# Clearing the slot table ahead of the first group, and pixels ahead of text, on SyncE's queue

## The chip, the cores and the metric

The kernel runs on one core of one Trainium2 chip. The metric is the device time of one execution, in microseconds (us); the median of three executions of the kernel before is 951.33 us (951.22 to 953.52).

## The reference

Input is 32 images of 3x96x96 and 32 texts of 77 tokens by 256. The computation, in float32:

```
tok    = patches(x, 16x16) @ W.T + b                  # 36 patches per image
h      = concat(cls, tok) + pos_enc; h = concat(h, txt)  # 32 x 114 x 256
n1     = layernorm(h)
h      = h + n1 + causal_attention(n1, Wq, Wk, Wv) @ Wo  # 16 heads of 64
x2     = layernorm(h)
gates  = softmax(x2 @ router_w + router_b)            # 8 experts, the best 2 per token
         capacity 570 tokens per expert, later tokens are dropped
out    = h + sum over chosen experts of gate * (gelu(x2 @ w1 + b1) @ w2 + b2)
```

## The kernel before, in words

All instructions are written out; the five engines' programs run side by side and are ordered by semaphores alone.

**Attention.** The 32 images are treated in 8 groups (g = 0 to 7) of 4 images. `body(g)` has a loop of 16 pairs (n = 0 to 15, plus 3 rounds of draining). In each round TensorE (PE) computes scores (L1232), weighs the values of an earlier pair (L1252), transposes probabilities (L1241), and does one projection of Q or K (L380 to L382). VectorE (DVE) takes the scores with their maximum (L983), ScalarE (ACT) does the exponentials (L706), GpSimd (POOL) the normalisation (L573). The scores of pair n+1 wait for DVE's maximum of pair n (`max_done`), so PE can run only about one round ahead of DVE.

**Work for the next group, inside the loop.** At n = 3 PE transposes the embedded patches of group g+1 and DVE puts them into rows 0 to 35 of `hraw`. At n = 7 and 8 DVE takes the layer norm's statistics over `hraw` (L809); ahead of the first it waits for `text_in`, the semaphore of the text of group g+1, which a DMA writes into rows 37 to 113 of the same tile. At n = 10 ACT packs the pixels of group g+2 from `pix` into `tok` (`pack`, L645), after waiting for `pix_in`. At n = 10 and 11 DVE normalises into `xn`, and at n = 13 PE transposes `xn`.

**SyncE's queue.** One engine, SyncE (SP), issues the direct loads and stores of the loop, strictly in the order of its program, each one after the other:

- `load_pixels(g)` (L398, L406): 12 DMAs of 36 KB into the even rows of `pix`, then a wait for the first six to land, a copy `pix<-pix`, a wait for the other six, and a second copy. The buffer is single: the load needs `packed` >= g, that is `pack(g-1)` done.
- `load_text(g)` (L409): one DMA of 308 KB into `hraw`. It needs `hx_done`, POOL's second sum of the group before over the same tile (L583, in round n = 1).
- `clear_slots()` (L437, L438): 8 DMAs of 605.6 KB from the tile `fill` (zeros and a spare row number) into the expert table `slots` in DRAM, and one of 570 KB into spare rows of the output. It needs `fill_done`; POOL writes `fill` once `stage_b`, in whose place it lies, is free. The first reader of `slots_cleared` is POOL's `dispatch`, after the loop of group 1.
- `set_out(g)` (L414 to L416): three DMAs that store the attention result of group g.

**Experts.** After the groups, each of the 8 experts gathers its 570 slots, does its two layers, and POOL adds the results into the output. It isn't touched by the change.

Of the kernel before, what the change touches and what calls it, by code (L numbers as in the profile page):

```python
# [26 lines left out]
B, CH, IMG = 32, 3, 96  # L27
# [4 lines left out]
T = 1 + NP + TXT  # L32
D = 256
H, DK = 16, 64
HD = H * DK
E, HID = 8, 1024
TOPK = 2
CAP = -(-B * T * 5 // (4 * E))
# [7 lines left out]
G = B // GB  # L46
# [24 lines left out]
def build(nc, x, txt, tokW, tok_b, cls_token, pos_enc, Wq, Wk, Wv, Wo,  # L71
          router_w, router_b, w1, b1, w2, b2, out, slots):
    ctx = ExitStack()
    with ctx:
        def sem(name):
            return ctx.enter_context(nc.semaphore(name))
# [98 lines left out]
        fill = nc.alloc_sbuf_tensor_at("fill", [T, CT, ROW], F32, offset=x2T_at + 4 * 2048)  # L175
# [33 lines left out]
        fill_done, cls_made, cls_in, base_in = sem("fill_done"), sem("cls_made"), sem("cls_in"), sem("base_in")  # L209
# [6 lines left out]
        embedded, embT_done, packed = sem("embedded"), sem("embT_done"), sem("packed")  # L216
        slots_cleared, out_set = sem("slots_cleared"), sem("out_set")
# [156 lines left out]
        def wait_all(eng, waits):  # L374
            for s, v in waits:
                eng.wait_ge(s, v)
# [14 lines left out]
        def _(sp):  # L391
            def load_pixels(g):

                for b in range(GB):
                    for c in range(CH):
                        src = x[GB * g + b, c].rearrange("(n r) w -> r n w", r=PX)
                        sp.dma_start(pix[2 * PX * c:2 * PX * (c + 1):2, b, :, :], src).then_inc(rows_in[b // 2] if g else first_in, 16)  # L398
                flat = pix[:, :, :, :].rearrange("p b n w -> p (b n w)")
                half = GB // 2 * NPS * IMG  # L400
                for i in range(2 if g else 0):

                    sp.wait_ge(rows_in[i], PIX_ROWS * g)
                    end = (i + 1) * half - HPX
                    start = 0 if i == 0 else half - HPX
                    sp.dma_start(flat[1:2 * PR:2, start:end], flat[0:2 * PR:2, start + HPX:end + HPX]).then_inc(pix_in, 16)  # L406

            def load_text(g):
                sp.dma_start(hraw[CLS + 1:T, :, :], txt[bass.ts(g, GB)].rearrange("b t d -> t b d")).then_inc(text_in, 16)  # L409

            def set_out(g):

                images = out[bass.ts(g, GT), :].rearrange("(b t) d -> t b d", t=T)
                sp.dma_start(images[1:1 + NP], h2[0:NP, :, :]).then_inc(out_set, 16)  # L414
                sp.dma_start(images[0:1], h2[CLS:CLS + 1, :, :]).then_inc(out_set, 16)
                sp.dma_start(images[1 + NP:T], h2[CLS + 1:T, :, :]).then_inc(out_set, 16)  # L416
# [14 lines left out]
            sp.dma_start(router_bb[:, :, :], router_b.rearrange("(o b e) -> o b e", o=1, b=1).broadcast_to([T, GB, E])).then_inc(small_in, 16)  # L431
            sp.wait_ge(packed, 1)
            load_pixels(1)
            def clear_slots():
                sp.wait_ge(fill_done, 2)
                for e in range(E):
                    sp.dma_start(slots[e * CAP:(e + 1) * CAP, :].rearrange("(t p) r -> p t r", p=T), fill[:, :, :]).then_inc(slots_cleared, 16)  # L437
                sp.dma_start(out[B * T:B * T + CAP, :].rearrange("(t p) r -> p t r", p=T), fill[:, :, 0:D]).then_inc(slots_cleared, 16)  # L438

            def body(g, first=False, last=False):  # L440
                jobs = Jobs(g)
                if not last:
                    sp.wait_ge(hx_done, 2 * g + 2)
                    load_text(g + 1)
                if g < G - 2:
                    sp.wait_ge(packed, g + 2)
                    load_pixels(g + 2)
                if first:
                    clear_slots()
                if not first:  # L450
                    wait_all(sp, jobs.emptied(jobs.last_before("O", 1)))
                    set_out(g - 1)

            body(0, first=True)
            for g in range(1, G - 2):
                body(g)
            body(G - 2)
            body(G - 1, last=True)
            jobs = Jobs(G - 1)
# [945 lines left out]
```

## Time and profile before

| what | value |
|---|---|
| median of 3 executions | 951.33 us |
| the three executions | 951.22, 951.33, 953.52 us |
| the profiled execution's own time | 953.52 us |
| span of its first to last instruction | 951.6 us |
| mean granted TensorE clock | 0.96 |
| PE busy | 869.6 us (91%) |
| group 0 | from about 52 to 138 us |
| groups 1 to 6 | about 81 us each |

The span is what the trace covers; the execution's own time is 1.9 us more. The clock is the share of full speed: 1.00 is 2.4 GHz, 0.50 is 1.2 GHz, and a stretch in between is a mix of both. "Idle before" with an engine behind an arrow is the time that an engine stood still and who ended it; a row without it followed on the instruction before.

### The profile page before, as it was taken

What the parts mean: (1) busy time and instruction counts of PE and PEld (TensorE: products, weight loads), DVE (VectorE), ACT (ScalarE), POOL (GpSimd) and SP (SyncE); (2) the same over time, 40 slices, a digit from 0 to 9 for tenths busy, and PEclk for the clock granted to TensorE, in tenths of its full rate; (3) what the DMA queues carried; (4) which work ended last, traced back from release to release, by engine and by line L of the source; (5) the groups of instructions that cost most, each with busy time, mean ns of one, the idle gap of its engine ahead of it and who ended that gap; (6) DMA issues with size and microseconds to landing.
All of it is one profiled execution on the core that took longest, in us unless ns stands there. A gap on an engine that the chain in (4) does not pass through costs nothing.

```text
span 951.6 us, 19817 instructions
## 1 busy us (share of the span) xinstructions
PE 869.6 (91%) x6897; PEld 754.2 (79%) x6897; DVE 556.2 (58%) x2433; ACT 516.0 (54%) x1686; POOL 370.5 (39%) x677
## 2 busy tenths in 40 slices
PE   4898999999999999999999999997708999999996
PEld 4676787797788778779777877875708999999996
DVE  3566347528645753863775485476236767777761
ACT  3368438807824961880684386186016555565551
POOL 2134225345425424543542653554430333322333
PEclk8799899999999999999999999998758999999999
DMA  8224302012002101200200200100135655444322
GB/s 252 50 58 132 98 13 60 2 41 74 1 8 65 43 1 42 71 2 22 68 16 1 59 9 2 38 2 1 24 100 179 158 117 134 102 121 121 83 26 25
DMA packets 61908, 57.64 MB, mean 61 GB/s; under 512 B 26784, under 2 KB 56652, under 8 KB 61697
## 3 DMA queue, kind: packets, MB, share of 16 engines
q1 hardware_dynamic: 41170, 45.15, 15.5%
q0 software_dynamic: 18944, 9.76, 6.5%
q10 hardware_dynamic: 1696, 1.49, 0.6%
q8 instruction: 55, 0.90, 0.4%
q14 instruction: 43, 0.34, 0.1%
HBM read 34.25 MB, written 21.89 MB: 59 GB/s over the span
## 4 chain that ended last, share of the span: by engine, by line
PE 82%; DVE 4%; POOL 4%; issue 4%; ACT 3%; DMA 1%; SPq 1%; POOLq 0%; DVEq 0%; ACTq 0%
PE bank L380 14%; PE bank L382 13%; PE bank L381 13%; PE pT_bank L1241 6%; PE score_bank L1232 6%; PE o_bank L1252 6%; PE score_bank L1130 4%; POOL pr L573 2%; PE o_bank L381 2%; PE o_bank L382 2%; PE o_bank L380 2%; PE score_bank L380 2%; PE score_bank L381 2%; PE score_bank L382 2%; ACT pr L706 2%
## 5 line engine op out<-in xcount | busy, mean ns | idle before, releaser
L573 POOL TENSOR_SCALAR pr<-pr,rc 114x114 f32<-114x114 f32 x512 | 179.7, 371 | 233.7 <-DVE rc L991 233.7
L706 ACT ACTIVATE pr<-sm,nb 114x114 f32<-114x114 f32 x512 | 192.1, 379 | 22.6 <-DVE nb L987 21.2
L983 DVE CUSTOM_DVE_ANT_0 sm<-score_bank,mask 114x114 f32<-114x114 f32 x512 | 110.5, 272 | 55.2 <-PE score_bank L1232 55.2
L604 POOL DMA_INDIRECT out_dram<-yout,dest x40 | 74.0, 1849 | 163.0 <-ACT yout L758 161.5
L554 POOL DMA_INDIRECT slots_dram<-rows,slot x64 | 72.8, 1137 | 128.2 <-DVE slot L950 93.3
L624 ACT ACTIVATE kT<-bank 128x456 f32<-128x456 f32 x64 | 34.1, 532 | 146.8 <-PE bank L382 146.8
L380 PE MATMUL bank<-xT_hi,wqkv_hi 128*128 128x456 f32 x256 | 103.5, 404 | 0.0
L1232 PEld LDWEIGHTS score_bank<-kT,qT 64*114 64x114 f32 x1024 | 62.1, 177 | 45.5 <-issue 35.3
L706 ACT ACTIVATION_READ_ACCUMULATOR pr<-sm,nb 114x1 f32 x512 | 97.0, 189 | 0.0
L381 PE MATMUL bank<-xT_lo,wqkv_hi 128*128 128x456 f32 x256 | 94.3, 368 | 0.0
L382 PE MATMUL bank<-xT_hi,wqkv_lo 128*128 128x456 f32 x256 | 94.3, 368 | 0.0
L1232 PE MATMUL score_bank<-kT,qT 64*114 64x114 f32 x1024 | 84.8, 284 | 9.1 <-DVE mx L983 6.0
L1241 PE MATMUL pT_bank<-ident,pr 114*114 114x114 f32 x512 | 78.1, 276 | 10.2 <-POOL pr L573 10.2
L700 ACT ACTIVATE pT<-pT_bank 114x456 f32<-114x456 f32 x128 | 70.5, 551 | 23.4 <-PE pT_bank L1241 23.2
L1252 PE MATMUL o_bank<-pT,vv 114*64 114x114 f32 x1024 | 79.2, 276 | 2.3 <-ACT pT L700 2.1
L1241 PEld LDWEIGHTS pT_bank<-ident,pr 114*114 114x114 f32 x512 | 49.6, 136 | 30.4 <-POOL pr L573 14.0
L380 PE MATMUL bank<-wo_hi,oT_hi 128*114 128x256 f32 x256 | 73.4, 287 | 0.0
L382 PE MATMUL bank<-wo_hi,oT_lo 128*114 128x256 f32 x256 | 72.8, 284 | 0.0
L381 PE MATMUL bank<-wo_lo,oT_hi 128*114 128x256 f32 x256 | 72.7, 284 | 0.0
L696 ACT ACTIVATE oT_hi<-o_bank 128x228 fp32r<-128x228 f32 x128 | 45.7, 357 | 47.3 <-PE o_bank L1252 47.3
L1252 PEld LDWEIGHTS o_bank<-pT,vv 114*64 114x64 f32 x1024 | 50.9, 137 | 22.9 <-issue 8.1
L784 DVE TENSOR_TENSOR oT_lo<-o_bank,oT_hi 128x228 fp32r<-128x228 f32 x128 | 47.9, 374 | 34.0 <-ACT oT_hi L696 33.5
(198 smaller groups left out, 2228.1 us busy)
## 6 DMA issues: line engine op xcount, KB each, us to landing
stage_a<-in_L_ffn_w_dram SPq DMA_DIRECT2D x8, 1024.0 KB, 5.0
stage_b<-in_L_ffn_w_dram SPq DMA_DIRECT2D x8, 1024.0 KB, 7.1
slots_dram<-fill SPq DMA_DIRECT2D x8, 605.6 KB
xs<-slots_dram SPq DMA_DIRECT2D x8, 605.6 KB
pix<-in_x_dram SPq DMA_DIRECT2D x96, 36.0 KB, 2.3
hraw<-in_txt_dram SPq DMA_DIRECT2D x8, 308.0 KB
out_dram<-h SPq DMA_DIRECT2D x8, 308.0 KB
pix<-pix SPq DMA_DIRECT2D x7, 216.0 KB, 2.6
```

Source lines behind the costliest of these rows:

```text
L380: pe.matmul(out_ap, a[0], b[0], start=start, stop=False)
L381: pe.matmul(out_ap, a[0], b[1], start=False, stop=False)
L382: return pe.matmul(out_ap, a[1], b[0], start=False, stop=stop)
L554: pool.indirect_dma_start(slots, bass.IndirectOffsetOnAxis(ap=slot[:, j, b:b + 1], axis=0), rows[k % 2][:, b, :], None, bounds_check=E * C ...
L573: p = pool.tensor_scalar(pr[:, m % 4, i, :], pr[:, m % 4, i, :], rc[:, m % 4, i:i + 1], 1.0, ALU.mult, ALU.mult)
L604: pool.indirect_dma_start(out, bass.IndirectOffsetOnAxis(ap=dest[e % 2][:, t:t + 1], axis=0), yout[:, t, :], None, compute_op=ALU.add).the ...
L700: act.activation(pT[:, m % 2, :, :], pT_bank[0:T, 0:4 * T].rearrange("p (i q) -> p i q", i=4), ACT.Copy).then_inc(pT_copied, 1)
L706: a = act.activation(pr[:, n % 4, i, :], sm[:, n % 2, i, :], ACT.Exp, bias=nb[:, n % 2, i:i + 1], scale=SCALE, accum_out=rs[:, n % 4, i:i ...
L983: m = dve.tensor_tensor_reduce(sm[:, n % 2, i, :], score_bank[i % 2][0:T, i // 2 * T:(i // 2 + 1) * T], mask[:, :], 1.0, NEG, ALU.add, ALU ...
L1232: m = pe.matmul(score_bank[h][0:T, b * T:(b + 1) * T], qT[head, c % 2, tokens], kT[head, c % 2, tokens], start=True, stop=True)
L1241: m = pe.transpose(pT_bank[0:T, i * T:(i + 1) * T], pr[:, n % 4, i, :], ident[0:T, 0:T])
L1252: m = pe.matmul(o_bank[n % 2][h * DK:(h + 1) * DK, b * T:(b + 1) * T], vv[:, b0 + b, v0:v0 + DK], pT[:, n % 2, 2 * b + h, :], start=True, ...
```

## The change

Two moves in SyncE's program; no instruction is added or taken away on any engine. `clear_slots()` is no longer a function called in group 0 behind the loads, but stands ahead of `body(0)`, right behind `load_pixels(1)`, with its wait for `fill_done`. And in each `body(g)` the pixels of group g+2, with their wait for `packed`, come ahead of the wait for `hx_done` and the text of group g+1.

```diff
             sp.wait_ge(packed, 1)
             load_pixels(1)
-            def clear_slots():
-                sp.wait_ge(fill_done, 2)
-                for e in range(E):
-                    sp.dma_start(slots[e * CAP:(e + 1) * CAP, :].rearrange("(t p) r -> p t r", p=T), fill[:, :, :]).then_inc(slots_cleared, 16)
-                sp.dma_start(out[B * T:B * T + CAP, :].rearrange("(t p) r -> p t r", p=T), fill[:, :, 0:D]).then_inc(slots_cleared, 16)
+            sp.wait_ge(fill_done, 2)
+            for e in range(E):
+                sp.dma_start(slots[e * CAP:(e + 1) * CAP, :].rearrange("(t p) r -> p t r", p=T), fill[:, :, :]).then_inc(slots_cleared, 16)
+            sp.dma_start(out[B * T:B * T + CAP, :].rearrange("(t p) r -> p t r", p=T), fill[:, :, 0:D]).then_inc(slots_cleared, 16)
 
             def body(g, first=False, last=False):
                 jobs = Jobs(g)
+                if g < G - 2:
+                    sp.wait_ge(packed, g + 2)
+                    load_pixels(g + 2)
                 if not last:
                     sp.wait_ge(hx_done, 2 * g + 2)
                     load_text(g + 1)
-                if g < G - 2:
-                    sp.wait_ge(packed, g + 2)
-                    load_pixels(g + 2)
-                if first:
-                    clear_slots()
                 if not first:
                     wait_all(sp, jobs.emptied(jobs.last_before("O", 1)))
                     set_out(g - 1)
```

## Rows read from the trace of the kernel before

**Rows 1.** The page: busy time by engine, and the chain that ended last.
```profile
PE 869.6 (91%) x6897; PEld 754.2 (79%) x6897; DVE 556.2 (58%) x2433; ACT 516.0 (54%) x1686; POOL 370.5 (39%) x677
...
PE 82%; DVE 4%; POOL 4%; issue 4%; ACT 3%; DMA 1%; SPq 1%; POOLq 0%; DVEq 0%; ACTq 0%
```

**Rows 2.** Waits of SP's queue: line, what ended them, us in total, times, longest.
```profile
SPq L409 <- POOL hx L583: 401.3, 7, 68.5
...
SPq L406 <- DMA pix<-in_x_dram: 8.7, 7, 2.2
```

**Rows 3.** Timeline of SP's queue, groups 0 and 1: start, duration, instruction, count.
```profile
30.99 2.04 SPq L406 DMA_DIRECT2D pix<-pix  x2
58.57 0.32 SPq L409 DMA_DIRECT2D hraw<-in_txt_dram  x1
58.93 7.70 SPq L398 DMA_DIRECT2D pix<-in_x_dram  x12
66.67 2.09 SPq L406 DMA_DIRECT2D pix<-pix  x2
68.80 30.20 SPq L437 DMA_DIRECT2D slots_dram<-fill  x8
99.05 4.91 SPq L438 DMA_DIRECT2D out_dram<-fill  x1
140.17 0.30 SPq L409 DMA_DIRECT2D hraw<-in_txt_dram  x1
140.51 8.12 SPq L398 DMA_DIRECT2D pix<-in_x_dram  x12
```

**Rows 4.** Timeline of POOL: the end of fill's making, and hx of group 0.
```profile
33.86 0.17 POOL L563 IOTA fill<- 114x5 f32 x1
...
57.27 1.27 POOL L583 TENSOR_TENSOR hx<-hraw,xn 114x512 f32<-114x512 f32 x1
```

**Rows 5.** Timeline of ACT: the packs of groups 1, 2 and 3.
```profile
37.78 2.27 ACT L645 ACTIVATE tok<-pix 96x1152 f32<-96x1152 f32 x1
...
84.07 2.19 ACT L645 ACTIVATE tok<-pix 96x1152 f32<-96x1152 f32 x1
...
166.47 2.19 ACT L645 ACTIVATE tok<-pix 96x1152 f32<-96x1152 f32 x1
```

**Rows 6.** Timeline of DVE: rounds 7 and 8 of group 0.
```profile
73.71 0.74 DVE L809 BATCH_NORM_STATS2 st<-hraw 114x6 f32<-114x256 f32 x2
74.64 0.63 DVE L788 COPY qT<-bank 128x456 f32<-128x456 f32 x1 [0.19 <-PE bank L382]
75.26 0.28 DVE L983 CUSTOM_DVE_ANT_0 sm<-score_bank,mask 114x114 f32<-114x114 f32 x1
...
76.05 0.09 DVE L983 DVE_READ_ACCUMULATOR2_ANT mx<- 114x1 f32 x1
```

**Rows 7.** Timeline of PE in group 0: rounds 8, 9 and 12.
```profile
74.53 0.66 PE L1232 MATMUL score_bank<-kT,qT 64*114 64x114 f32 x8
...
77.15 0.37 PE L382 MATMUL bank<-xT_hi,wqkv_lo 128*128 128x456 f32 x1
77.45 0.66 PE L1232 MATMUL score_bank<-kT,qT 64*114 64x114 f32 x8
...
94.38 1.12 PE L1232 MATMUL score_bank<-kT,qT 64*114 64x114 f32 x8 [2.11 <-DVE mx L983]
```

**Rows 8.** Stretches: window, its length, busy time by engine, clock, DMA share, GB/s.
```profile
4.00:6.00 2.00, 0.32 (x2) 0.35 (x3) 0.00 (x0) 0.00 (x0) 0.00 (x0) 1.00 1.16 300
...
60.50:61.00 0.50, 0.50 (x6) 0.48 (x5) 0.47 (x7) 0.49 (x3) 0.00 (x0) 1.00 0.83 275
61.50:62.00 0.50, 0.50 (x4) 0.35 (x4) 0.00 (x0) 0.50 (x4) 0.50 (x2) 1.00 0.57 124
...
72.00:112.00 40.00, 37.36 (x292) 28.21 (x290) 21.28 (x122) 30.58 (x110) 15.10 (x42) 0.91 0.42 133
...
113.00:114.00 1.00, 1.00 (x6) 0.77 (x5) 0.69 (x1) 0.00 (x0) 0.00 (x0) 1.00 0.07 25
...
92.00:94.00 2.00, 0.27 (x3) 0.05 (x1) 1.72 (x9) 1.30 (x4) 0.00 (x0) 0.94 0.42 132
94.00:100.00 6.00, 5.62 (x28) 4.05 (x28) 2.28 (x18) 4.00 (x19) 2.79 (x8) 0.50 0.42 130
```

## The prediction

> **What bounds the kernel now.** I read the page first: PE is busy for 91% of the span and holds 82% of the chain that ended last, while SP's queue holds 1% of it and DMA 1% [rows 1]. So a change on SP's queue can gain next to nothing directly; it can only take away or add a stall of PE. The waits of SP's queue say how loosely it runs: ahead of the seven texts it stood 401.3 us in all for POOL's `hx` [rows 2]. Then SP's timeline: in group 0 the text goes out at 58.57 us, the pixels take 7.70 us of issue behind it, the two copies 2.09 us, and the clears start at 68.80 us; their eight issues take 30.20 us and the ninth 4.91 us, until 103.96 us [rows 3]. The reader is to see that the clears come last in group 0, where nothing stands behind them on the queue until 140.17 us [rows 3]. The windows show what they do: from 72 to 112 us the DMA engines move a steady 133 GB/s at a busy share of only 0.42, and the traffic ebbs to 25 GB/s in the stretch from 113 to 114 us [rows 8]. The nine transfers are 8 x 605.6 + 570 KB, some 5.4 MB, so their end follows from that rate, and SP's issues of 4 to 5 us each follow the same pace: SP is held back by the transfers in front.
>
> **The change, part by part.**
>
> *Clears ahead of group 0.* SP is free at 30.99 + 2.04 = 33.03 us [rows 3], and `fill` is complete at 33.86 + 0.17 = 34.03 us [rows 4]. So the clears start at about 34.1 us, 34.7 us earlier than now. Their issue takes 103.96 - 68.80 = 35.2 us, to 69.3 us; their traffic ends as long after the first issue as now, 113.5 - 68.8 = 44.7 us, so at about 78.8 us. Nothing that waits for their result gains: POOL's dispatch comes after group 1. What gains nothing costs something here, because the text of group 1 is now behind them. It used to leave SP at 58.57 us, 15.1 us ahead of its reader, DVE's statistics of round 7 at 73.71 us [rows 3, 6].
>
> *Pixels ahead of the text, group 0.* `packed` for them is there at 37.78 + 2.27 = 40.05 us [rows 5], so their wait costs nothing. From 69.3 us SP issues twelve pixel DMAs: 7.70 us if nothing holds them, until 77.0 us. They land only when the clears ahead of them in the same queue have drained, at 78.8 us. Twelve times 36 KB at the best rate of the loads of this place, 275 GB/s [rows 8], is 1.6 us; with about 1.3 us to landing (the wait ahead of a copy is 8.7 / 7 = 1.2 us on average, 2.2 at most [rows 2]) the second half is in at 81.7 us. The second copy's issue and the text's are 0.6 and 0.3 us more, with their order behind the wait: the text leaves SP at about 82.6 us. Now it leaves at 58.57 us, and the traffic that it makes is over by about 61.7 us: 275 GB/s at 60.5 to 61.0 us, down to the pixels' 124 GB/s after 61.5 us [rows 3, 8]. That is 3.1 us; with the copy's traffic just ahead I take 3.4. The text lands at T = 86.0 us.
>
> *What T costs.* Behind the wait for the text on DVE stand both statistics of round 7 (0.74 us), the copy of Q and the maxima of round 8, which free PE's scores of round 9 (from 73.71 to the last maximum at 76.14 us, 2.4 us, 0.2 of it a wait that will be gone) [rows 6]. ACT, POOL and PE then wait for DVE. PE works on until the scores and the projection of round 8 are done, at 77.4 us, and stands then [rows 7]. Its scores of round 9 start at T + 2.3 = 88.3 us, where they started at 77.45 us [rows 7]: 10.9 us later. PE is busy without a gap in these rounds now, so nothing later takes that back; after the wait all engines are where they were, moved.
>
> *The clock.* The trace has one such stop in this group: 2.11 us ahead of the scores at 94.38 us. The stretch from 92 to 94 us has PE busy for 0.27 us, and from 94 to 100 us the clock is 0.50, that is 1.2 GHz [rows 7, 8]; eight score matmuls take 1.12 us there, 0.66 us at 2.4 GHz. A stop of 11 us will bring the lower level too. I estimate 5.5 us of PE's work at it, like the 6 us of that row, and work that would run nearly twice as fast: 2.5 us lost (estimate 1.7 to 3.3). The old stop at round 12 has its own cause (pack, K copy, normalisation and transposes in a row on ACT and DVE) and stays; I leave its low stretch in the sum, though it may go (up to 2.9 us less).
>
> *Steady groups.* For g of 1 to 5 the pixels of group g+2 go out at round 10 of the group before, when `pack` has freed `pix`, and not at round 1 of their own group. They are now ready long before they are read: issued from 140.51 for 8.12 us and two copies, read at 166.47 us without a wait [rows 3, 5]. Earlier is worth 0. The text keeps its place behind `hx_done`, at round 1: the pixels ahead of it are out some 40 us before. The store of the group before starts 10 us earlier, and its reader is the end of the group. Queues passed: the pixels' wait for `packed` now holds back text and store, but `packed` comes at round 10 and the text's own wait ends seven rounds and a whole closing stage later. Cost 0; if that cover were gone, a text late by x would cost x less the 15 us of slack. Bounds: -0.5 to +0.5 us for all of it, since contention with POOL's dispatches at the group boundary only shrinks.
>
> *Sum.* 10.9 + 2.5 + 0 = 13.4 us on the profiled execution's 953.52 us, 966.9 us. That execution is 2.2 us above the median shown, so on 951.33 us it gives 964.7; I say 964.5 us.
>
> *Bounds of T.* Least: if pixels and text don't queue behind the clears' traffic at all, the text leaves at 77.0 + 2.1 = 79.1 and lands at 82.2 us; PE's scores 7.1 us late. Most: if SP can't issue a pixel DMA until the clears have drained, it is 78.8 + 7.7 + 2.1 + 3.1 = 91.7 us, 16.6 us late. I take 86.0 because SP's own issues show a queue that admits new work while about two clears are still outstanding (it leaves the last at 103.96, their traffic ends at 113.5).
>
> The clears' DMA share of 0.42 against up to 1.16 in the first loads [rows 8] says that they keep only part of the engines busy. By it T would be an estimated 85 to 86 us.
>
> **The rivals.** (a) *The queue passes small loads by*: T = 82.2, 7.1 us of shift and 1.7 to 2.5 of clock, 9.2 us in all: 960.5 us. For it: the DMA share of 0.42 leaves room. Against: one queue, and SP's issues at the clears' pace. (b) *SP is held for the whole drain*: T = 91.7, 16.6 + 2.5 = 19.1 us: 970.4 us. For it: issues of 4.91 us show that SP is held. Against: a pixel DMA is 36 KB, a sixteenth of a clear. (c) *Faster*: with no clears beneath rounds 9 to 16, the low-clock stretch from 94 to 100 us doesn't come, 2.9 us less, 948.4 us. This decides only if the text lands by 75.2 us, from where the delay of DVE is nil; the clears' issue alone ends at 69.3 and the pixels' 7.7 later, so it needs clears that move at twice their 133 GB/s. (d) *No change*: the text is early enough and the clock repeats itself: 951.3 us; it has the same condition as (c).
>
> **How the numbers follow.** Forecast 0.58 (own range 961 to 968 us, T of 84 to 88 and the clock's two stretches), (a) 0.17, (b) 0.18, (c) 0.03, (d) 0.04. The range 959 to 971 us takes in (a) and (b). A difference of 0.3%, 2.9 us, is what a measurement of this kernel can tell from none: faster 0.03, same 0.04, slower 0.93.
>
> **What would show it.** In the changed trace: clears issued from about 34 to 69 us; the text issued at 82 to 83 us, not 58.57; a wait of DVE at the statistics of round 7 (L809) for the text's DMA of some 12 us, ended at 85 to 87 us, the first wait of DVE on a DMA in the loop; PE idle from 77.4 to 88 us and a clock of 0.50 right behind; groups 1 to 7 as long as now. The prediction is wrong if that wait is missing or under 8 us, if a second wait appears in groups 1 to 6, or if group 0 wins its loss back later.

## The result

The changed kernel takes 967.25 us in the median of four runs (965.38 to 967.66), the kernel before 951.81 us beside it (951.22 to 953.52): a ratio of 1.0155, 95% interval 1.0136 to 1.0175, so about 15 us slower (the ratios here are formed from all the runs of a set and differ a little from the quotient of the two medians). A second timing of the same two kernels, for one of the experiments below, gave 967.79 and 953.60 us, ratio 1.0146 (1.0123 to 1.0169), 14 us. The profiled execution of the changed kernel took 964.54 us itself, with a span of 962.6 us.

The page of the changed kernel, the lines that answer to [rows 1]:

```profile
PE 869.2 (90%) x6897; PEld 753.9 (78%) x6897; DVE 555.8 (58%) x2433; ACT 516.0 (54%) x1686; POOL 370.4 (38%) x677
...
PE 76%; SPq 5%; DVE 5%; POOL 4%; ACT 4%; issue 3%; DMA 2%; ACTq 1%; POOLq 0%; DVEq 0%
```

No engine works longer; PE's busy time is the same within half a microsecond. What is new is in the chain: SP's queue now holds 5% of it, where it held 1%, and PE 76% instead of 82%. The work isn't more, the wait is. The timeline of SP's queue of the changed kernel, which answers to [rows 3] (start, duration, instruction, count):

```profile
31.11 2.16 SPq L406 DMA_DIRECT2D pix<-pix  x2
33.34 29.74 SPq L436 DMA_DIRECT2D slots_dram<-fill  x8
63.12 5.02 SPq L437 DMA_DIRECT2D out_dram<-fill  x1
68.18 12.10 SPq L398 DMA_DIRECT2D pix<-in_x_dram  x12
80.41 1.89 SPq L406 DMA_DIRECT2D pix<-pix  x2
82.34 0.53 SPq L409 DMA_DIRECT2D hraw<-in_txt_dram  x1
98.76 8.60 SPq L398 DMA_DIRECT2D pix<-in_x_dram  x12
...
150.44 0.30 SPq L409 DMA_DIRECT2D hraw<-in_txt_dram  x1
...
230.98 0.32 SPq L409 DMA_DIRECT2D hraw<-in_txt_dram  x1
```

The clears are issued until 68.14 us, and the text of group 1 leaves SP at 82.34 us instead of 58.57. Its reader on DVE, which answers to the first row of [rows 6]:

```profile
85.83 0.75 DVE L806 BATCH_NORM_STATS2 st<-hraw 114x6 f32<-114x256 f32 x2 [13.06 <-DMA hraw<-in_txt_dram]
```

DVE stood 13.06 us for the text. In the kernel before that row has no wait at all. PE, answering to [rows 7]:

```profile
76.13 0.37 PE L382 MATMUL bank<-xT_hi,wqkv_lo 128*128 128x456 f32 x1
87.95 1.11 PE L1229 MATMUL score_bank<-kT,qT 64*114 64x114 f32 x8 [11.45 <-DVE mx L980]
```

PE did its work of round 8, stood 11.45 us, and came back at half the speed: eight score matmuls take 1.11 us, against 0.66 us in the rounds ahead of the stop. The chain that ended last says in order of time whose those microseconds are (start, duration, what; the changed kernel, 60 to 95 us):

```profile
68.18 5.04 SPq L398
73.26 0.62 SPq L398
...
79.05 0.60 SPq L398
79.69 2.05 DMA pix<-in_x_dram
81.76 0.54 SPq L406
82.34 3.47 DMA hraw<-in_txt_dram
85.83 0.75 DVE st L806 x2
```

In this stretch no compute engine stands on the chain: it runs through SP's issues, then through two landings, and reaches DVE at 85.83 us. The stretches of the changed kernel, answering to [rows 8] (window, length, busy by engine, clock, DMA share, GB/s):

```profile
45.00:65.00 20.00, 19.26 (x146) 15.66 (x145) 11.13 (x59) 10.67 (x45) 6.33 (x16) 1.00 0.42 131
...
76.50:87.90 11.40, 0.01 (x1) 0.00 (x0) 2.06 (x11) 0.00 (x0) 0.00 (x0) 0.60 0.39 105
87.90:92.40 4.50, 4.45 (x25) 3.76 (x26) 3.04 (x21) 3.69 (x16) 2.89 (x9) 0.51 0.00 0
```

The clears go at 131 GB/s with a DMA share of 0.42, as before. In the stop PE is busy for 0.01 us of 11.4, and in the 4.5 us behind it the clock is 0.51: 1.2 GHz for PE's first work. The loss stays in group 0. From the text issued in group 1 to the one issued in group 2 it is 230.98 - 150.44 = 80.54 us; in the kernel before it is 220.72 - 140.17 = 80.55 us, by [rows 3] and this line of the same timeline:

```profile
220.72 0.31 SPq L409 DMA_DIRECT2D hraw<-in_txt_dram  x1
```

### The profile page after: what moved, and what is told of

Read it like the earlier page. It is cut to its first block, busy times and chain, and to the rows that moved or that the text cites. A ratio compares the mean times of both kernels' runs of the same rounds, so it can differ in the third digit from the quotient of the medians.

```text
span 962.6 us, 19817 instructions
## 1 busy us (share of the span) xinstructions
PE 869.2 (90%) x6897; PEld 753.9 (78%) x6897; DVE 555.8 (58%) x2433; ACT 516.0 (54%) x1686; POOL 370.4 (38%) x677
## 4 chain that ended last, share of the span: by engine, by line
PE 76%; SPq 5%; DVE 5%; POOL 4%; ACT 4%; issue 3%; DMA 2%; ACTq 1%; POOLq 0%; DVEq 0%
PE bank L380 13%; PE bank L382 12%; PE bank L381 12%; PE pT_bank L1238 6%; PE o_bank L1249 6%; PE score_bank L1229 6%; PE score_bank L1127 3%; SPq L436 3%; POOL pr L570 2%; PE o_bank L380 2%; PE o_bank L381 2%; PE o_bank L382 2%; PE score_bank L380 2%; PE score_bank L381 2%; PE score_bank L382 2%
## 5 line engine op out<-in xcount | busy, mean ns | idle before, releaser
L621 ACT ACTIVATE kT<-bank 128x456 f32<-128x456 f32 x64 | 34.1, 533 | 146.8 <-PE bank L382 146.8
```

## The experiments

My theory: the text of group 1 is late because it stands behind the clears (and the pixels) on SP's one queue; DVE waits for it in round 7; PE stops; the low clock adds to it. Rivals: the order of pixels and text is at fault by itself; the DMA engines, not the queue, are what is short; clears cost in proportion wherever they lie early. Ratios are against runs of the kernel before on the same chip.

**One move alone: the clears.**

```diff
             load_pixels(1)
+            clear_slots()          # as defined before, the nine clears
             def body(g, first=False, last=False):
                 ...               # text ahead of pixels, as before
-                if first:
-                    clear_slots()
```

> The kernel before with one of the two moves alone: the nine clears ahead of group 0; in every group the text stays ahead of the pixels. My theory (the text of group 1 is late because it stands behind the clears on SP's queue, and DVE's statistics of round 7 wait for it): the text leaves SP at about 68.3 us, right behind the last clear, and its packets follow the clears' traffic, which ends at about 78 us, so it lands at T = 80 to 81 us; DVE waits 7 to 8 us, PE 6 us, plus 2 us of low clock: some 8 us over the kernel before, 959 to 960 us. Rival (the pixels ahead of the text are what makes it late): no wait of DVE, 952 us. Rival (SP's issue is what counts, the queue's traffic doesn't hold the text): the text lands at 68.3 + 3.1 = 71.4 us, ahead of round 7, 952 us.

Measured: 960.17 us beside 953.88, ratio 1.0078 (1.0052 to 1.0103), 7.4 us with an interval of 5 to 10. SP's queue, DVE and PE of this kernel:

```profile
63.33 5.03 SPq L438 DMA_DIRECT2D out_dram<-fill  x1
68.40 5.03 SPq L409 DMA_DIRECT2D hraw<-in_txt_dram  x1
...
80.57 0.75 DVE L808 BATCH_NORM_STATS2 st<-hraw 114x6 f32<-114x256 f32 x2 [6.65 <-DMA hraw<-in_txt_dram]
...
82.69 1.11 PE L1231 MATMUL score_bank<-kT,qT 64*114 64x114 f32 x8 [5.04 <-DVE mx L982]
```

With the text straight behind the clears DVE still waits 6.65 us (7 to 8 expected). About half of the loss is the clears' alone. The text's own issue, 0.3 us elsewhere, takes 5.03 us: SP is held in it. The issue ends at 73.43 us and the text is there at 80.57, 7.1 us later; in the changed kernel, where the clears' traffic was over by then, it was 3.0 us (82.87 to 85.83). So the text pays both for SP's held issue and for the traffic ahead of it on the queue.

**The other move alone: the pixels ahead of the text.** The text and pixel blocks of `body` change places as in the change; `clear_slots()` stays in group 0 behind both.

> The kernel before with the other move alone: in each group the pixels ahead of the text; the clears stay behind both in group 0. My theory: SP issues the pixels of group 2 at 40 us, when pack(1) is done, stands for POOL's hx as before, issues the text at 58.6 us and the clears from 59 us: no wait of DVE for the text, in group 0 or later, and the time of the kernel before, 952 us (951 to 954). Rival (the early pixels disturb a steady group, by their traffic or the new wait for pack): a few tenths of a us to 2 us per group, 953 to 962 us.

Measured: 951.86 us beside 953.88, ratio 0.9988 (0.9975 to 1.0002): no difference. The queue shows why:

```profile
40.82 7.70 SPq L398 DMA_DIRECT2D pix<-in_x_dram  x12
48.57 2.09 SPq L406 DMA_DIRECT2D pix<-pix  x2
59.32 0.32 SPq L409 DMA_DIRECT2D hraw<-in_txt_dram  x1
59.68 31.75 SPq L437 DMA_DIRECT2D slots_dram<-fill  x8
```

Without clears in front the pixels run in a time in which SP had stood still, and the text leaves right after `hx`. So the swap costs nothing by itself; behind the clears it puts a further 14 us of pixels' issues and landings ahead of the text (its issue starts at 82.34 instead of 68.40 us). Of that the text arrives 5.3 us later (85.83 against 80.57), since it no longer pays for the held issue and the slow landing itself, and DVE's wait, which also begins 1.1 us earlier, is 6.4 us longer (13.06 against 6.65). The swap has a price only where the clears are in front.

**The same order, but the text on another queue.**

```diff
 # SP: load_text(g + 1) only for g >= 1; in ACT's body(0), at round 3:
+                    if first and n == 3:
+                        act.wait_ge(hx_done, 2)
+                        act.dma_start(hraw[CLS + 1:T, :, :], txt[bass.ts(1, GB)].rearrange("b t d -> t b d")).then_inc(text_in, 16)
```

> The changed kernel, but the text of group 1 alone is issued by ACT, at its round 3 of group 0 (about 60 us), on ACT's own DMA queue, while SP is still issuing the clears. My theory (the text is late only because of its place on SP's queue): it lands within 3 to 5 us of its issue, at 63 to 66 us, amid the clears' traffic; no wait of DVE in round 7, and 952 to 953 us (ACT pays 0.6 us for the issue). Rival (the DMA engines are what is taken, whatever the queue): the text lands with the clears' end, 76 to 79 us, DVE waits 3 to 6 us, 956 to 961 us.

Measured: 954.92 us beside 953.88, ratio 1.0008 (0.9995 to 1.0021): the loss is gone but for what the interval leaves, at most 2 us. ACT's issue, SP's last clear, two stretches and the reader:

```profile
59.08 0.56 ACTq L673 DMA_DIRECT2D hraw<-in_txt_dram  x1
```

```profile
65.94 4.99 SPq L437 DMA_DIRECT2D out_dram<-fill  x1
```

```profile
61.00:62.00 1.00, 1.00 (x9) 0.93 (x7) 0.73 (x5) 0.99 (x4) 0.44 (x2) 1.00 0.74 245
62.00:63.00 1.00, 1.00 (x9) 0.82 (x8) 0.41 (x1) 1.00 (x7) 0.94 (x3) 1.00 0.42 131
```

```profile
74.17 0.74 DVE L809 BATCH_NORM_STATS2 st<-hraw 114x6 f32<-114x256 f32 x2
```

The text is a bump to 245 GB/s, where the clears alone have 131, over within 3 us of its issue, and DVE has no wait. The clears gave way a little: the one that SP issued at 60.02 us took 5.88 us of issue, against 4.3 to 5.2 in the changed kernel. The rival "the engines are what is short" falls: the place on the queue is what made the text late. The Trainium skill, "DMA: Bandwidth & Descriptors", section "Queues, rings and completion order", states that SP and ACT each own a row of rings on the same sixteen engines and that an engine takes turns between rows with work; this trace agrees, with the text through at about 62 us while SP was issuing clears until 70.9 us.

Something is left in this kernel, since the pixels of group 2 are still behind the clears. ACT, which packs them in round 10, waits 2.57 us for them, and PE stands 3.13 us where the kernel before had a stop of 0.51 us:

```profile
87.19 2.14 ACT L642 ACTIVATE tok<-pix 96x1152 f32<-96x1152 f32 x1 [2.57 <-DMA pix<-pix]
...
89.81 1.12 PE L1232 MATMUL score_bank<-kT,qT 64*114 64x114 f32 x8 [3.13 <-ACT kT L621]
```

The next stop, at round 12, is 0.58 us instead of 2.11, so that part of it comes back.

**The same order, the same bytes, other shapes.** The nine parts of 96 partitions go first, then the nine of 18.

```diff
-                sp.dma_start(slots[...], fill[:, :, :])                    # 114 partitions, 9 in all
+            for p0, p1 in ((0, 96), (96, T)):                              # 96 and 18 partitions, 18 in all
+                sp.dma_start(slots[...][p0:p1], fill[p0:p1, :, :])
```

> The changed kernel, but each clear of 114 partitions is split into one of 96 and one of 18, the nine of 96 first (18 DMAs in place of 9, the same bytes). If the clears are slow because 114 partitions keep only six of the sixteen DMA engines busy, as their DMA share of 0.42 hints, the 96-partition parts run at over twice 133 GB/s and a DMA share near 0.9 or more, the traffic is over by 54 to 58 us instead of 78, the pixels of group 2 are out by about 60 us, the text by 61, landed by 65 us: no wait of DVE, 952 us. Rival (133 GB/s is what such writes to DRAM get, however they are spread): traffic to about 78 us and later through twice the issues, and 965 to 969 us as the changed kernel.

Measured: 952.96 us beside 953.88, ratio 0.9996 (0.9979 to 1.0012). The queue, the clears' stretch and the reader:

```profile
33.88 11.80 SPq L437 DMA_DIRECT2D slots_dram<-fill  x8
45.73 2.08 SPq L438 DMA_DIRECT2D out_dram<-fill  x1
...
68.52 0.54 SPq L409 DMA_DIRECT2D hraw<-in_txt_dram  x1
```

```profile
36.00:52.00 16.00, 16.00 (x93) 13.49 (x92) 8.06 (x9) 4.51 (x5) 0.00 (x0) 1.00 0.95 278
```

```profile
73.49 0.74 DVE L807 BATCH_NORM_STATS2 st<-hraw 114x6 f32<-114x256 f32 x2
```

278 GB/s at a share of 0.95, twice the rate. The text leaves at 68.5 us and not at the 61 I had expected, since the eighteen issues and the pixels still take SP until then, but it lands ahead of its reader and nothing waits. By the Trainium skill's rule ("DMA: Bandwidth & Descriptors", "Why a DMA increments its semaphore by 16 and not by 1") 114 partitions use six engines, 96 use sixteen. The trace agrees in kind: it names no engines, and the shares of 0.42 and 0.95 are 2.3 times apart, where six and sixteen engines would be 2.7.

**A part of the clears ahead.** The changed kernel with the first five, or seven, of the nine clears ahead of group 0 and the others behind the text of group 1.

> The changed kernel with five of the nine clears ahead of group 0 and four behind the text of group 1. Theory (the loss is the text's lateness against round 7, through SP's held issues): the five are issued by about 49 us, the pixels of group 2 by 61 us (the first held about 5 us, as the changed kernel's), the text leaves at about 63 us and lands at 67, ahead of its reader at about 73 us: no wait of DVE, 952 to 954 us. Rival (any clears beneath the start of group 0 cost time by themselves, through the memory or the queue): half of the changed kernel's loss, 958 to 961 us.

> The same with seven clears ahead of group 0 and two behind the text. By the theory: the seven are issued by about 58.3 us, the pixels by 70.5, the text leaves at about 73 us and lands at 76 to 77; DVE waits 3 to 4 us in round 7, and PE, which can work on for some 1.5 us longer, loses 1.5 to 2.5 us; the clock may or may not fall behind so short a stop: 954 to 957 us. By the rival of a cost in proportion to the clears moved (7/9 of 15.4 us): 965 us.

Measured: five ahead 952.44 us, ratio 0.9994 (0.9979 to 1.0008); seven ahead 958.47 us, ratio 1.0049 (1.0032 to 1.0066), 4.7 us. SP's queue with five ahead:

```profile
34.35 14.55 SPq L436 DMA_DIRECT2D slots_dram<-fill  x5
48.95 12.84 SPq L398 DMA_DIRECT2D pix<-in_x_dram  x12
...
64.07 0.53 SPq L409 DMA_DIRECT2D hraw<-in_txt_dram  x1
```

and with seven ahead, DVE and PE:

```profile
78.60 0.75 DVE L809 BATCH_NORM_STATS2 st<-hraw 114x6 f32<-114x256 f32 x2 [5.06 <-DMA hraw<-in_txt_dram]
...
80.72 0.66 PE L1232 MATMUL score_bank<-kT,qT 64*114 64x114 f32 x8 [3.45 <-DVE mx L983]
```

So it is no cost in proportion: five of nine clears cost nothing, seven 4.7 us, nine 14 to 15. There is a slack, and only what goes beyond it is paid. Counted by the text's issue it is 11 us: with seven ahead the text left at 74.39 us, 15.8 us later than the 58.57 of the kernel before [rows 3], and DVE waited 5.06. For seven I had expected 1.5 to 2.5 us of stop and 954 to 957 us; both were exceeded, with 3.45 us and 958.47 us, as the text left at 74.39 us and not at 73. The 1.3 us between the stop and the loss go with a low clock. The eight score matmuls right behind the stop still take 0.66 us, but a microsecond later PE is at 1.2 GHz, until about 85 us (window, length, busy by engine, clock, DMA share, GB/s):

```profile
83.00:84.00 1.00, 1.00 (x5) 0.95 (x4) 0.81 (x7) 0.65 (x3) 0.34 (x1) 0.50 0.41 145
```

**The clears moved the other way**, into group 1 behind the store of group 0.

> The kernel before with the nine clears moved the other way, into group 1 behind the store of group 0 (about 153 to 188 us), so that no clears lie beneath group 0. It measures what the clears cost where they were. Theory (they were hidden whole): no gain, 951 to 954 us; the low-clock stretch at round 12 of group 0 comes or stays away as it did in the profiles so far. Rival (they cost group 0 up to the 3 us of that stretch): 949 to 950 us.

Measured: 953.75 us beside 953.42, ratio 1.0001 (0.9989 to 1.0013). Within 0.13% the clears cost nothing where they were. Nor did they cost group 1 what they might have freed in group 0: from the text issued in group 1 to the next it is 218.29 - 137.75 = 80.54 us in this kernel, as before. So there was nothing to win by taking them from beneath group 0. The stop of PE at round 12 was as long as ever in this profile, but no low clock came behind it, and the profiled execution took 951.88 us:

```profile
94.17 0.66 PE L1232 MATMUL score_bank<-kT,qT 64*114 64x114 f32 x8 [2.10 <-DVE mx L983]
```

**The changed kernel again**, unedited.

> The changed kernel once more, unedited, for a second profile of it. Its first profile (964.5 us) had a stop of PE of 11.45 us and 4.4 us of work at the low clock behind it, but no low-clock stretch at round 12 of group 0, which the kernel before's profile has (6.8 us long), and its own time was 2.7 us under the median of its runs. Theory (the median is made of executions that have that second stretch): this profile shows the same stop, and either it has the second stretch and an own time of 966 to 968, or it hasn't and is at 964 to 965. Rival (the 2.7 us lie elsewhere): an own time near 967 without a second stretch in group 0 or a longer start.

Measured: its profiled execution took 968.18 us (span 966.3), with a stop of 10.93 us. Round 12 of group 0, where PE stops for the pack and the normalisation, in the first profile of the changed kernel:

```profile
106.86 0.66 PE L1229 MATMUL score_bank<-kT,qT 64*114 64x114 f32 x8 [2.10 <-DVE mx L980]
```

and in the second:

```profile
86.85 0.75 DVE L806 BATCH_NORM_STATS2 st<-hraw 114x6 f32<-114x256 f32 x2 [12.54 <-DMA hraw<-in_txt_dram]
...
88.97 1.12 PE L1229 MATMUL score_bank<-kT,qT 64*114 64x114 f32 x8 [10.93 <-DVE mx L980]
...
108.35 1.12 PE L1229 MATMUL score_bank<-kT,qT 64*114 64x114 f32 x8 [2.11 <-DVE mx L980]
```

The same stop of 2.1 us is followed by the low clock in one execution (1.12 us for eight matmuls) and not in the other (0.66 us). The spans differ by 3.7 us, of which 1.5 lie ahead of these scores (106.86 against 108.35 us) and the rest behind. The second profile compares best with the kernel before's, which has that stretch too: from 94.38 [rows 7] to 108.35 us is 13.97 us, of which 10.93 are the stop and 0.6 a later start of the statistics' round (its wait began at 86.85 - 12.54 = 74.3 us, where it was 73.7), and some 2.4 us are left for the low clock behind the stop. In the first profile the same working gives 2.0 us: from the scores of round 9 to those of round 12 it is 106.86 - 87.95 = 18.9 us, against 94.38 - 77.45 = 16.9 in the kernel before [rows 7].

**Is there a version that beats both?** The split of 96 and 18 partitions, put where it stands on the chain: the experts' slot loads, of which the first ends a wait of 21 us of PE. Attention and the order of SP's queue are the kernel before's.

```diff
-                sp.dma_start(xs[e % 2][:, :, :], slots[...])               # 114 partitions
+                for p0, p1 in ((0, 96), (96, T)):
+                    sp.dma_start(xs[e % 2][p0:p1, :, :], slots[...][p0:p1])
```

> The kernel before, with each load of the experts' slots (114 partitions) split into one of 96 and one of 18 partitions; the attention part is as before. The wide clears showed that the split lets such transfers run nearly twice as fast. The load for expert 0 stands on the chain that ended last, 6.5 us from its issue to PE's first transpose. If the split works for loads too, those 6.5 us become 3.5 to 4.5 us and the kernel is 2 to 3 us faster, 949 to 950 us beside 952 to 953. Rival (the load is bound by latency or by the weights that are loaded beside it): no difference, 952 us.

Measured: 952.50 us beside 953.42, ratio 0.9985 (0.9970 to 1.0000). The step on the chain, in the kernel before and then in this one:

```profile
710.20 6.50 DMA xs<-slots_dram
...
711.35 5.01 DMA xs<-slots_dram
```

Then also with the broadcast of b2 and the slots of expert 1 held back until expert 0's have landed:

> The kernel before with the split slot loads, and the broadcast load of b2 and the slots of expert 1 issued only when the slots of expert 0 have landed. The split alone took the step from that load's issue to PE's first transpose from 6.5 to 5.4 us, beside 116 to 231 GB/s of other loads. Theory (the loads issued just behind share the engines with it): 3.5 to 4.5 us, 1 to 2 us less than with the split alone, and 950 to 951 us, the first version clear of both kernels by 0.2 to 0.3%. Rival (b2b then comes late for the second layer, or the load is bound by its landing): 952 to 953 us.

Measured: 952.99 us beside 953.60, ratio 0.9989 (0.9977 to 1.0002).

```profile
711.38 4.49 DMA xs<-slots_dram
```

The load gets shorter, from 6.5 us to 5.0 and 4.5, but both intervals touch no change. I expected 2 to 3 us and 1 to 2 more; the load keeps most of its time with this split, even with the other two loads held back, and what keeps it there isn't shown. Neither is a clear gain, and the kernel before stays the best in substance.

## Why the prediction was right, and where it was not

It forecast 964.5 us in a range of 959 to 971, slower; measured was 967.25. By its own steps:

- *The clears' place and rate.* Expected issue from 34.1 to 69.3 us; it was 33.34 to 68.14, at 131 GB/s. The order of things held.
- *The pixels' issue: the step that missed.* I had SP issue the twelve in 7.70 us, to 77.0 us, and wait for the clears' drain. They took 12.10 us: the first was held 5.04 us, the others took 0.60 each. I had taken a held issue to be a matter of the bytes or pieces that the new transfer brings. The runs show otherwise: a pixel load of 36 KB was held 5.04 us, a text of 308 KB 5.03, a clear of 606 KB, from the third on, 4.3 to 5.2. Whatever came next behind these clears was held about as long. The drain itself was as forecast: the traffic falls from 147 GB/s at 76 to 78 us to 78 GB/s at 78 to 79. But the longer issue covered it, so the landing behind the last pixel DMA was quick (2.05 us), and the pixels were in at 81.7 us as forecast, but by another way. My two errors, 3.3 us of issue too little and as much of drain too much, cancelled by luck; the text left at 82.34 us (82.6 forecast) and DVE went on at 85.83 (86.0).
- *What waits, and what it costs.* DVE at the statistics of round 7, 13.06 us (some 12 forecast); PE 11.45 and 10.93 us in the two profiles (10.9 forecast). The scores of round 9 came 10.5 and 11.5 us later than before, where I had 10.9. The wait is 1.6 us longer than the stop in all four profiles that have it: 13.06 and 11.45, 12.54 and 10.93, 6.65 and 5.04, 5.06 and 3.45. In the first, PE works on for 3.7 us after DVE has stopped (72.77 to 76.50 us) and comes back 2.1 us after DVE has (85.83 to 87.95), and 3.7 less 2.1 is the 1.6.
- *The clock.* 2.5 us forecast, about 2.0 us left over in the first profile and 2.4 in the second.
- *Steady groups.* 0, by the length of 80.54 us and by the run with the pixels' move alone. The slack of 15 us that I gave the text in this part was too large: it runs from the text's issue to its reader, and the text must also land in it. The runs show 11 to 12 us.
- *The rivals.* (a), the queue passes small loads by, fell: the text landed at 85.8, not 82.2. (b), SP held for the whole drain, fell too: the first pixel DMA was held, but only until 73.22 us, with the clears' traffic going on to 78. (c), the low stretch at round 12 gone, did happen in the first profile, but taking the clears from beneath it isn't enough: the second profile of the same program has it, and with the clears moved later the time was the same.
- *The sum and the time.* 13.4 us forecast; 14.8 and 13.9 us measured by the two ratios. The forecast time is 2.7 us low, more than the sum is. In the first timing, by medians, 2.0 us of this are the sum (15.4 us) and 0.5 the base, 951.81 against my 951.33; in the second the forecast is 3.3 us low, 0.8 by the sum (14.2 us) and 2.3 by the base. The sets of 25, 31 and 17 runs of the kernel before have medians of 953.88, 953.42 and 953.60, so the median of three was a low base, and the 966.9 us that I had from the profiled execution was nearer than the 964.5 that I said. What spreads these runs is open. One thing fits: of the profiles with no stop for the text or the pixels, the two without a low clock at round 12 (wide clears, late clears) took 951.54 and 951.88 us, the five with it 953.12 to 954.55.

## What to carry to other kernels

Before you move transfers forward on a queue that issues in order, look at what stands behind them and when its reader comes: here a load of 0.3 us of issue with 11 to 12 us of slack was put behind 5.4 MB that nobody waited for. If bulk must go early, send only as much as fits into the gap, put it on another queue than the load with a deadline, or shape it so that it runs on all the DMA engines; behind each of the three alone no loss could be told from none. And measure first what the moved work costs where it is: had I had the run with the clears moved later, it would have said that there was nothing to gain.

## What the runs showed of the hardware that I had not expected

- Behind the clears of 114 partitions on SP's queue the next DMA was held about 5 us in its issue, whatever its own size (36 KB 5.04 us, 308 KB 5.03 us). The first two clears of a row were not: they took 0.46 and 1.18 us, the later ones 4.3 to 5.2.
- A transfer to DRAM from 114 partitions ran at 131 GB/s with a DMA share of 0.42; the same bytes from 96 and then 18 partitions at 278 GB/s with 0.95.
- The same stop of 2.1 us of PE at the same place of one program was followed by the 1.2 GHz level in one execution and by 2.4 GHz in another. From those scores to the text's issue in the next group it was 154.30 - 108.35 = 45.9 us in the one and 150.44 - 106.86 = 43.6 us in the other, a difference of 2.4 us.
